# Maxima carried in spare rows of the queries' tiles by an identity product, and the value products of a slot in one burst

## The edit

In each 8 rows of a tile the split terms fill rows 0 to 5, and rows 6 and 7 were zero in queries and keys. Row 6 of three of the four blocks of a head now carries the three bf16 parts of the maximum. `k_rows` is filled with -1 ahead of the stacked terms, so that the spare rows of the keys hold -1. For each two slots `turn_max` copies the two query tiles with a product by the identity into one bank and adds the turned maxima in the spare rows with four more products, and `keep_max` stores the 128x512 result as `q_less`, bf16. The column product takes `q_less` in place of `q_rows`, and the subtracting product `b_less` is gone. With it goes the column product's lead of one step: it is issued in its own step. `attend` is called twice in a row after the third step of a slot rather than once after the second and once after the third.

```diff
+MAX_ROW = TERMS
+PV_STEP = 2
...
-        m_left = sb("m_left", [P, 2, QUADS, MT])
-        m_part = sb("m_part", [P, 2, P], BF16)
-        mT = two("mT", [P, L], BF16)
-        take = sb("take", [P, MT, P], BF16)
+        m_left = sb("m_left", [P, 2, MT, QUADS])
+        m_part = sb("m_part", [P, 2, MT, P], BF16)
+        q_less = two("q_less", [P, MT, L], BF16)
...
@@ turn_max
-                for q in range(2):
-                    t = nc.tensor.matmul(chunk(B_BANK[e % RING], q), m_part[:, q], ident_bf[:], start=True, stop=True)
+                bank_of = B_BANK[e % RING]
+                u, s, t0 = where(g * MT)
+                for k in range(MT):
+                    nc.tensor.matmul(bank_of[:, k * L:(k + 1) * L], ident_bf[:],
+                                     q_rows[u][:, t0 + k, s * L:(s + 1) * L], start=(k == 0), stop=False,
+                                     skip_group_check=True)
+                for k in range(MT):
+                    for q in range(2):
+                        t = nc.tensor.matmul(chunk(bank_of, 2 * k + q), m_part[:, q, k], ident_bf[:], start=False,
+                                             stop=True, skip_group_check=True)
                 t.then_inc(m_turn, 1)
...
@@ b_ready, b_half, b_less
             def b_ready(T, f):
                 e = place["exp", T, f]
+                if f == 0 and T % MT == 0:
+                    pe.wait_ge(b_taken, place["max", T // MT] + 1)
                 if e >= RING:
                     pe.wait_ge(b_taken, e - RING + 1)
...
-                nc.tensor.matmul(B_BANK[place["exp", T, f] % RING][:, i * L:(i + 1) * L],
-                                 k_rows[u][rows_of(j), t, k0:k0 + P], q_rows[u][rows_of(j), t, s * L:(s + 1) * L],
-                                 start=(i == 0), stop=False, skip_group_check=True)
-
-            def b_less(T, f, i):
-
-                j = b_head(f)
-                if f == 0 and i == 0 and T % MT == 0:
-                    if T == 0:
-                        pe.wait_ge(take_set, 1)
-                    pe.wait_ge(b_taken, place["max", T // MT] + 1)
                 m = nc.tensor.matmul(B_BANK[place["exp", T, f] % RING][:, i * L:(i + 1) * L],
-                                     take[rows_of(j), T % MT], mT[T // MT % 2][rows_of(j)],
-                                     start=False, stop=True, skip_group_check=True)
+                                     k_rows[u][rows_of(j), t, k0:k0 + P], q_less[T // MT % 2][rows_of(j), T % MT],
+                                     start=True, stop=True)
                 if i == 1:
                     m.then_inc(b_mm, 1)
...
@@ slot (TensorE)
-                    ahead = T * QUADS + f + 1
-                    if 0 <= ahead < SLOTS * QUADS:
-                        b_ready(ahead // QUADS, ahead % QUADS)
+                    if 0 <= T < SLOTS:
+                        b_ready(T, f)
                     if i < SLOTS:
                         a_ready(i, f)
                     for half in range(2):
-                        if 0 <= ahead < SLOTS * QUADS:
-                            b_half(ahead // QUADS, ahead % QUADS, half)
+                        if 0 <= T < SLOTS:
+                            b_half(T, f, half)
                         if i < SLOTS:
                             a_half(i, f, half)
-                        if 0 <= T < SLOTS:
-                            b_less(T, f, half)
                     if i in MAX_AT and f == MAX_STEP:
                         turn_max(MAX_AT.index(i))
-                    if f in (1, 2) and 0 <= T - 1 < SLOTS:
-                        attend(T - 1, f - 1)
+                    if f == PV_STEP and 0 <= T - 1 < SLOTS:
+                        for k in range(SC):
+                            attend(T - 1, k)
...
@@ keep_max (ScalarE)
-                nc.scalar.activation(mT[g % 2][:], B_BANK[place["max", g] % RING][:, 0:L], ACT.Copy
+                nc.scalar.activation(flat(q_less[g % 2]), B_BANK[place["max", g] % RING][:], ACT.Copy
                                      ).then_inc(b_taken, 1)
...
@@ set_ones, split_max (GpSimd)
-                nc.gpsimd.memset(k_rows[u][:], 0.0)
+                nc.gpsimd.memset(k_rows[u][:], -1.0)
...
-                    return m_part[:].rearrange("p q (j r) -> p q j r", r=ROWS)[:, :, :, c:PARTS * MT:PARTS]
+                    return m_part[:].rearrange("p q t (j r) -> p q t j r", r=ROWS)[:, :, :, :, c * TROWS + MAX_ROW]
```

More of the change, by code:

```diff
@@ L139 @@
 FOURTH = [("a_wqk", (2, P)), ("a_wv", (D,)), ("a_wo", (D,)), ("a_ln", (2,)), ("a_w1", (FFN,)),
-          ("a_w2", (NF, D)), ("a_b1", (NF,)), ("a_b2", (D,)), ("take", (MT,))]
+          ("a_w2", (NF, D)), ("a_b1", (NF,)), ("a_b2", (D,))]
 def size(shape):
@@ L322, in build @@
             "a_mm a_max b_mm b_taken apv_mm pv_out sums_moved pv_moved pv_rest")
-        m_part0, m_left_done, m_part1, m_part2, m_turn, take_set = sems(
-            "m_part0 m_left_done m_part1 m_part2 m_turn take_set")
+        m_part0, m_left_done, m_part1, m_part2, m_turn = sems("m_part0 m_left_done m_part1 m_part2 m_turn")
         sums_inv, att_done, ao_mm, o_done, o_turn, oT_done = sems("sums_inv att_done ao_mm o_done o_turn oT_done")
@@ L900, in parts @@
                 def parts(c):
-                    return m_part[:].rearrange("p q (j r) -> p q j r", r=ROWS)[:, :, :, c:PARTS * MT:PARTS]
+                    return m_part[:].rearrange("p q t (j r) -> p q t j r", r=ROWS)[:, :, :, :, c * TROWS + MAX_ROW]
                 h, t = g * MT // TILES, g * MT % TILES
-                src = mx[h][:, :, t:t + MT].rearrange("p q t j -> p q j t")
+                src = mx[h][:, :, t:t + MT]
                 pool.wait_ge(a_max, (g + 1) * (MT * QUADS))
@@ L949, in _ @@
                         set_ones(0)
-                        pool.wait_ge(loaded[3], 16)
-                        nc.gpsimd.tensor_copy(take[:], w["take"].unsqueeze(2).to_broadcast([P, MT, P])
-                                              ).then_inc(take_set, 1)
                 if what == "prepare":
@@ L1161, in constants @@
     mask = (np.arange(P)[:, None] <= np.arange(P)[None, :]).astype(np.float32)
[L1163 to L1167, removed]
+    return xpos, mask, own, block, mean, np.eye(P, dtype=np.float32)
 def kernel(**inputs):
@@ L1176 @@
     f = {k[len("L0_ffn_"):]: np.asarray(v) for k, v in inputs.items() if k.startswith("L0_ffn_")}
-    xpos, mask, own, block, mean, take, ident = constants()
+    xpos, mask, own, block, mean, ident = constants()
     def rows(t):
@@ L1208 @@
         "a_wqk": np.stack([tiles(f["wq"]), tiles(f["wk"])], axis=1), "a_wv": f["wv"],
-        "a_wo": tiles(f["wo"].T).T, "take": take, "a_ln": columns(f["ln_g"], f["ln_b"]),
+        "a_wo": tiles(f["wo"].T).T, "a_ln": columns(f["ln_g"], f["ln_b"]),
     }
```

## The program it belongs to

```python
x = _layernorm(x + _L0_attn_ref(x, ...), axis=-1)     # 2 retention layers
...
def _L0_ffn_ref(x, ln_g, ln_b, wq, wk, wv, wo, gate_w, w1, b1, w2, b2):
    H = 32
    ...
    q = (xn @ wq).reshape(B, S, H, hd)                # hd = 4
    k = (xn @ wk).reshape(B, S, H, hd)
    v = (xn @ wv).reshape(B, S, H, hd)
    att = jnp.einsum('bqhd,bkhd->bhqk', q, k) / np.float32(np.sqrt(hd))
    p = jax.nn.softmax(att, axis=-1)
    o = jnp.einsum('bhqk,bkhd->bqhd', p, v).reshape(B, S, D) @ wo + x
    ...                                               # experts: gelu(o @ w1 + b1) @ w2 + b2
x = _layernorm(x + _L0_ffn_ref(x, ...), axis=-1)
```

## Baseline

| what | value |
|---|---|
| time, median of 2 | 353.8 us (353.71 to 353.89) |
| the profiled execution: its time | 354.33 us |
| its span on the slowest core (core 2) | 352.2 us |
| spans of the 8 cores | 340.8 to 352.2 us |
| mean granted TensorE clock, core 2 (core 0) | 0.764 (0.808) |
| busy: TensorE matmuls, VectorE, ScalarE, GpSimd | 78%, 55%, 40%, 18% |
| chain that ended last: TensorE, VectorE, ScalarE | 59%, 14%, 10% |

### Its profile

One profiled execution on the slowest core, in us unless ns is written; L12 is line 12 of the kernel. 1 busy time (PEld: TensorE's weight loads), 2 busy tenths in 40 slices (PEclk: granted clock), 3 DMA queues, 4 the chain that ended last, 5 costly groups with the idle time before them and its releaser, 6 DMA issues.

```text
span 352.2 us, 5706 instructions; the slowest of 8 cores (340.8 to 352.2 us)
## 1 busy us (share of the span) xinstructions
PE 276.3 (78%) x2248; PEld 138.7 (39%) x2248; DVE 194.3 (55%) x415; ACT 142.6 (40%) x262; POOL 64.8 (18%) x126
## 2 busy tenths in 40 slices
PE   0869994996999859854877787788888988989962
PEld 0436773673568646612122232232122221222862
DVE  2578746423876464652966657795557555400054
ACT  1032051340320504421056667775554555444720
POOL 4730002211000022228412211111100111100122
PEclk9989995798999858965558889996555555555798
DMA  7900000000000000014002210100100002000201
GB/s 159 306 14 2 1 2 0 0 2 0 1 2 2 1 0 2 0 44 134 0 4 71 66 46 5 28 2 1 24 7 2 2 1 32 0 2 0 28 20 45
DMA packets 6098, 9.30 MB, mean 26 GB/s; under 512 B 744, under 2 KB 5288, under 8 KB 5944
## 3 DMA queue, kind: packets, MB, share of 16 engines
q1 hardware_dynamic: 5976, 8.87, 10.0%
q0 software_dynamic: 96, 0.07, 0.2%
HBM read 4.21 MB, written 0.52 MB: 13 GB/s over the span
## 4 chain that ended last, share of the span: by engine, by line
PE 59%; DVE 14%; ACT 10%; SPq 5%; DMA 5%; issue 4%; POOL 2%; POOLq 0%; DVEq 0%; ACTq 0%
PE bank L649 13%; PE bank L622 11%; ACT prob_a L807 5%; PE bank L494 5%; PE bank L459 4%; PE bank L447 4%; PE bank L481 4%; PE bank L551 4%; DVE mx L1071 3%; PE bank L558 3%; SPq L407 2%; DMA att_n<-pv_s 2%; ACT pv_s L817 2%; DMA pack<-first 2%; DVE xh_a L188 2%
## 5 line engine op out<-in xcount | busy, mean ns | idle before, releaser
L1071 DVE TENSOR_REDUCE mx<-bank 128x2 f32<-128x512 f32 x128 | 84.2, 689 | 52.8 <-PE bank L606 52.1
L807 ACT ACTIVATE prob_a<-bank 128x512 f32<-128x512 f32 x128 | 74.8, 598 | 57.1 <-PE bank L633 56.8
L622 PE MATMUL bank<-q_rows,k_rows 32*128 32x256 bf16 x256 | 54.6, 350 | 26.6 <-ACT prob_a L807 24.4
L606 PE MATMUL bank<-k_rows,q_rows 32*128 32x256 bf16 x256 | 60.9, 351 | 4.3 <-DMA k_rows<-part_a 3.5
L633 PE MATMUL bank<-mT,take 32*128 32x256 bf16 x256 | 61.2, 351 | 0.0
L649 PE MATMUL bank<-prob_a,v_ones 128*8 128x256 f32 x512 | 55.9, 524 | 0.7 <-ACT prob_a L807 0.7
L622 PEld LDWEIGHTS bank<-q_rows,k_rows 32*128 32x128 bf16 x256 | 13.5, 99 | 85.5 <-ACT prob_a L807 70.5
L1016 DVE TENSOR_TENSOR scratch<-bank,pack 128x512 f32<-128x512 f32 x32 | 20.2, 685 | 13.0 <-PE bank L447 12.8
L180 POOL TENSOR_TENSOR var<-mv,eps 128x4 f32<-128x4 f32 x10 | 2.0, 201 | 120.8 <-DVE mv L173 120.8
L907 POOL CAST m_part<-mx 128x16 bf16<-128x16 f32 x16 | 3.6, 224 | 101.8 <-DVE mx L1071 101.8
L606 PEld LDWEIGHTS bank<-k_rows,q_rows 32*128 32x128 bf16 x256 | 17.3, 104 | 9.9 <-DVE mx L1071 5.9
(11 more groups left out here) (128 smaller groups left out, 395.9 us busy)
## 6 DMA issues: line engine op xcount, KB each, us to landing
q_rows<-part_a SPq DMA_DIRECT2D x12, 128.0 KB, 2.4
k_rows<-part_a SPq DMA_DIRECT2D x12, 128.0 KB, 2.5
pack<-third SPq DMA_DIRECT2D x1, 1286.0 KB, 14.3
pack<-second SPq DMA_DIRECT2D x1, 901.0 KB, 11.4
pack<-fourth SPq DMA_DIRECT2D x1, 836.0 KB, 15.8
pack<-first SPq DMA_DIRECT2D x1, 580.0 KB, 6.8
x<-x SPq DMA_DIRECT2D x2, 256.0 KB, 5.7
att_d<-pv_s SPq DMA_DIRECT2D x16, 32.0 KB
```

The lines of the kernel that those rows point to most:

```text
L606: m = nc.tensor.matmul(A_BANK[(a * QUADS + j) % 3][:, i * L:(i + 1) * L], q_rows[u][rows_of(j), t, q0:q0 + P], k_rows[u][rows_of(j), t, s ...
L622: nc.tensor.matmul(B_BANK[place["exp", T, f] % RING][:, i * L:(i + 1) * L], k_rows[u][rows_of(j), t, k0:k0 + P], q_rows[u][rows_of(j), t, ...
L807: nc.scalar.activation(prob_a[T % 2][:, b_head(f)].rearrange("p k q -> p (k q)"), B_BANK[place["exp", T, f] % RING][:], ACT.Exp, scale=AE ...
L1071: nc.vector.tensor_reduce(mx[a // TILES][:, :, a % TILES, j], A_BANK[(a * QUADS + j) % 3][:].rearrange("p (q k) -> p q k", q=2), AX.X, ALU.max
```

## Measured

The kernel now needs 11.2% less time.

The changed kernel takes 315.62 us (median of 11 runs, 312.29 to 319.73) against 353.8 us; the ratio is 0.888, with a 95% interval of 0.883 to 0.893. In some executions the cores of one die were granted less clock than the others; the ratios leave these out, and where an experiment has no ratio for that reason, its lowest time is given too. The profiled execution took 316.78 us, with a span of 314.7 us on its slowest core, again core 2. The spans of the eight cores are 306.3 to 314.7 us, and core 2's mean granted clock is 0.878 where it was 0.764.

A forecast was written before the change was run, and what follows sets the result against it. It held the attention bound not by one engine's work alone but by product order and ring waits. Gains of 10 us at the half clock, 4.5 at the full and 2.5 in the first pairs made 17: 337 us, range 326 to 349.

The forecast's parts named there:

- The ring wait: Attention: the column product's lead, with three banks, made it wait for the exponential of two steps before, at worst 1.27 us.
- the removed products: Attention: subtracting products run beside the two score products in other row groups, so removing them hardly shortens a step.
- The 1.27 us that I called the worst wait: Attention: longest wait of the leading column product for the exponential of two steps before, 1.27 us.
- a floor near 5.9 us in two slots: Attention at full clock: VectorE, busy 16.84 of 20 us, keeps two slots from falling below near 5.9 of 6.96 us.
- Eight pairs of slots at the half clock: Attention at half clock: net gain about 1.2 us in two slots; 8 such pairs give 10 us.
- my sum: Whole attention: 10 us at the half clock, about 4.5 at the full clock, perhaps 2.5 in the first pairs; together 17.
- 4.5 us for 4.5 pairs: Attention at full clock: 4.5 pairs of slots save about 4.5 us.
- the eighth pair of my sum: One of the 8 pairs of slots taken at the half clock, each with a net gain of about 1.2 us.
- The first pairs: Start of the attention: the first three pairs, with the preparation between them, save perhaps 2.5 us.
- The burst saves changes between score and value products: Attention at half clock: fewer such changes, and fewer score steps following each other, gain an estimated 0.7 us in two slots.
- The larger turn: Attention at half clock: 1,024 columns in place of 256 at each turn cost an estimated 0.7 us more in two slots.
- The strongest way to no gain: Whole attention: denser TensorE held at half clock, 16 pairs take 141 us for 144; a remaining ring wait makes 355 us.

## Review

### Why the prediction was right in direction and wrong in size

The change puts the maxima into spare rows of the queries, so that the subtracting product is not needed any more, the column product (keys by queries, from which ScalarE makes the exponentials) is issued in its own step and not one step ahead, and the value products of a slot (one tile of four heads) go in one burst. Once in two slots TensorE turns the maxima; the time from one turn to the next is the pace meant below. I had predicted 337 us with a range of 326 to 349; 315.62 us was measured, a gain of 38 us and not 17.

**The main cause of the gain is that the column product lost its lead of one step.** With the lead put back into a kernel that has all else of the change but the burst, the time went from 305.4 to 359.5 us (lowest of 4 runs each, with 353.3 and 352.1 us for the kernel before beside them), the whole gain and more. At the same full clock two slots take 7.17 us with the lead and 5.62 us without it, and TensorE's idle time in them 1.94 and 0.43 us; that is nearly the whole difference. The clock goes with it: it is 1.00 in the steady attention without the lead and falls to 0.50 for stretches with it. Of the 37.5 us by which the slowest core's span fell, about 21 us are the clock and 9 us the pace. The lead means this: a step's exponential is released only after TensorE has issued the column product of the step after, and with three banks that product waits for the exponential of two steps before. So ScalarE never has more than two banks' worth of work, and each of its other jobs is felt: TensorE stood for 1.46 us behind one copy of value sums. Without the lead the waits at that place are 0.29 us, and two slots take 5.96 us and not 6.96 at the same full clock. The lead and the late release of the exponential were only put in and taken out together, so no run shows what a lead with the release straight behind its own product would cost. The subtraction in spare rows was made to permit the new order: in the kernel before, the subtracting product uses the same rows as its column product, and the two were kept a step apart so that it could run beside the others. This is an argument; no run has the subtracting product without the lead.

Point by point:

- *The ring wait is what counts, and the removed products hardly shorten a step.* Right. Leaving out the third product alone, lead kept, gave 349.0 us, 1.3% (ratio 0.987, interval 0.977 to 0.997), and two slots at the full clock took 6.84 us and not 6.96. The 1.27 us that I called the worst wait is that of the half clock; at the full clock it is 1.46 us.
- *At the full clock VectorE's load sets a floor near 5.9 us in two slots.* The number came out, 5.96 us, but by luck and not as a floor: with the burst undone two slots take 5.62 us, with VectorE busy for 19.0 of 20 us. VectorE's load isn't fixed either: cut at the turns it is 5.53 us in two slots before and 5.07 us after, and seven reductions in a row took 4.38 us with the burst undone where one alone takes 0.69 us.
- *Eight pairs of slots at the half clock, with 1.2 us to gain in each.* This is the step that failed. I took the clock's course in the kernel before as given and summed the gain within it. In the kernel after these pairs don't run at the half clock. The idle time was undersized as well: cut at the turns (249.48 to 269.53 us) it was 1.57 us in two slots and not 1.2. But the large error is the clock. Core 2's clock was 0.50 from 244 to 320 us before; after, it is 1.00 from 208 to 284 us. Seven pairs that took 70.5 us take 42.9. At the old pace at the full clock they would take 49.2, so about 21 us of the gain is the clock, a term that my sum didn't have. The pace at the full clock, which my sum gave 4.5 us for 4.5 pairs, gave 9 us for eleven pairs (3.0 and 6.2). The end of the kernel, behind the last turn, got 5.0 us shorter; the eighth pair of my sum lies there, with 1.2 us, and the rest I had not counted.
- *The first pairs, with the preparation between, save 2.5 us.* Missed on the slowest core: from the second to the fifth turn it takes 30.0 us where it took 29.3 us; the clock is low there in parts (0.50 to 0.90 in stretches of 4 us). On six of the eight cores the same stretch got 4.9 to 6.1 us shorter, more than I had forecast. Whether the half clock itself gives the 1.2 us of my sum in a steady stretch was not measured, for no kernel without the lead stayed in it.
- *The burst saves changes between score and value products.* Wrong in sign for the time. Undone on the changed kernel, two slots go from 5.96 to 5.62 us; done alone on the kernel before, it costs 4.6% (371.1 us). The saving itself is there: with the burst TensorE is busy for 4.71 us in two slots at the full clock, without it for 5.18 us. But its idle time rises from 0.43 to 1.25 us, for while 16 products run in a row, ScalarE runs out of scores.
- *The larger turn costs 0.7 us in two slots at the half clock.* At the full clock the part of it that copies the queries costs nothing that can be seen in the changed kernel: 5.96 us with it and without it. At the half clock the size is about right where the lead is kept: without the subtracting product two slots took 9.93 us with the small turn and 10.56 us with the larger one, ScalarE's longer copy included.
- *The strongest way to no gain: the half clock from the start of the attention.* It went the other way. Its 355 us doesn't follow from its terms either: 141 us in place of 144 would give 351 us, and a wait of 1.27 us more in each of 16 pairs about 371 us.

How the lead brings the clock down is shown only as far as this: in all five kernels with the lead the clock is at 0.50 for stretches of the attention, after the preparation is over; in the three without it, it is 1.00 from 210 to 270 us on all eight cores. Why it does so was not shown. The busy share doesn't tell the two apart: 17.61 of 20 us at 0.50 before, 16.29 of 20 at 1.00 after. The order isn't all that counts: with the subtracting product left out and the lead kept, seven of eight cores held 1.00 to 265 us or longer, where the kernel before lost it between 235 and 245 us. Adding wide products with no use to the kernel before raised the median of the mean clocks of cores 0 to 3 from 0.768 to 0.826 and made it 2.2% faster (ratio 0.978, interval 0.969 to 0.986), so what TensorE does with its time bears on the clock too; but the changed kernel keeps its clock with its copy products left out (317.3 us). The Trainium skill, page "TensorE: Matmul & The Clock Gate", section "What's actually happening", says that the chip sets the clock "based on how busy the PE has been recently" and that activity releases the throttle. By that rule a TensorE that gets through the same slots in less time would rather keep its clock, and the runs agree in this direction. But the 76 us at 0.50 went with TensorE counted busy for 84% to 92% of each 20 us, so here the clock could not be told from the busy share of the profile.

### What to carry to other kernels

Look first at how many buffers of a ring are in use at once: a producer that runs ahead but releases its consumer only behind the next issue takes one buffer of three away. Ask of every change that alters TensorE's pace what it may do to the granted clock, and give that outcome its own term, with both paces taken from the trace (here 6.96 and 10.03 us for the same two slots): it was the largest term. Price a change at one clock as well, between two turns of the same kind on a core that holds it: the difference in idle time then tells the wait from the work. Don't gather TensorE's work in bursts where another engine lives on its small products; in this kernel a burst of 1 us at the full clock was already too long for a ring of three, and cost 0.34 us in two slots.

### What was not expected of the hardware

The clock's state hung on the order of the products more than on their amount. The same score, copy and value products gave a clock of 1.00 in the attention in one order (two slots in 5.62 us); in another, with the column products one step earlier and their exponentials released behind the next one, it fell to 0.50 for stretches on all eight cores (359.5 us against 305.4 by the lowest times). And added products without use made a kernel faster, 347.67 us against 356.55 us, for the clock they brought with them.
